# The router bias of a mixture-of-experts layer, as a one-row product on TensorE

## The edit

The bias no longer is added by VectorE. For each tile of 128 tokens TensorE first multiplies one row of ones (1 x 128) by one row of the bias (1 x 8) into the tile's columns of PSUM, and the logit product accumulates on it. VectorE's `max` and `max_index` read PSUM where they read the SBUF tile `logit`; `largest` runs where it ran, with no add ahead of it. The next writer of the bank waits for the indices where it waited for the add.

```diff
-            def logits(job):
+            def largest(job):
                 _, n, t0, t1, _ = job
                 dve.wait_ge(logit_mm, n + 1)
-                dve.wait_ge(s_rw, 32)
-                nc.vector.tensor_tensor(logit[:, t0:t1, :], columns(job, NE).rearrange("p (t n) -> p t n", n=NE),
-                                        rb[:, None, :].broadcast_to([P, t1 - t0, NE]), ALU.add).then_inc(logit_ok, 1)
-
-            def largest(job):
-                _, n, t0, t1, _ = job
-                dve.wait_ge(logit_ok, n + 1)
                 for t in range(t0, t1):
-                    last = nc.vector.max(top[:, t, :], logit[:, t, :])
+                    last = nc.vector.max(top[:, t, :], columns(job, NE)[:, (t - t0) * NE:(t - t0 + 1) * NE])
                 last.then_inc(top_ok, 1)
...
-                    last = nc.vector.max_index(top_i[:, t, :], top[:, t, :], logit[:, t, :])
+                    last = nc.vector.max_index(top_i[:, t, :], top[:, t, :], columns(job, NE)[:, (t - t0) * NE:(t - t0 + 1) * NE])
                 last.then_inc(topi_ok, 1)
...
-                elif now == (2, 3, 0):
-                    logits(done)
                 elif now == (2, 3, 1):
                     largest(done)
...
             for job in LAST_JOBS:
-                logits(job)
                 largest(job)
...
                 elif what == "logit":
                     pe.wait_ge(s_rw, 32)
+                    pe.wait_ge(consts_ok, 5)
                     pe.wait_ge(h2T_ok, n + 1)
                     for t in range(t0, t1):
-                        last = mm(ps[:, bank, t * NE:(t + 1) * NE], h2T[:, t * P:(t + 1) * P], rwT[:, :], start=True, stop=True)
+                        mm(ps[:, bank, t * NE:(t + 1) * NE], ones_f[0:1, :], rb[0:1, :], start=True, stop=False)
+                        last = mm(ps[:, bank, t * NE:(t + 1) * NE], h2T[:, t * P:(t + 1) * P], rwT[:, :],
+                                  start=False, stop=True)
                     last.then_inc(logit_mm, 1)
...
                             elif (g, t) == (3, 0):
-                                pe.wait_ge(logit_ok, b)
+                                pe.wait_ge(topi_ok, b)
                             post_step(JOBS[b - 1], POST[g, t])
...
             for job in LAST_JOBS:
-                pe.wait_ge(logit_ok, job[1] + 1)
+                pe.wait_ge(topi_ok, job[1] + 1)
                 post_step(job, "place")
```

More of the change, by code:

```diff
@@ L157, in adaln_moe_program @@
         h2T = sb("h2T", [P, S])
-        logit = sb("logit", [P, TB, NE])
         top = sb("top", [P, TB, NE])
@@ L270, in adaln_moe_program @@
             sem(n) for n in ("max_t", "out_t", "attn_t", "wo_mm", "h2_t", "logit_mm", "place_mm"))
-        mpart_hi, mpart_ok, logit_ok = (sem(n) for n in ("mpart_hi", "mpart_ok", "logit_ok"))
+        mpart_hi, mpart_ok = (sem(n) for n in ("mpart_hi", "mpart_ok"))
         attn_rec, attn_ok, attnT_ok, x1_ok, stats2_ok, mv2_ok, h2T_ok, h2_scaled, h2_ok, token_ok = (
```

## The program it belongs to

```python
h = _layernorm(x, axis=-1) * (1 + cb) + sb
x_flat = h.reshape(N, D)                       # N = 4 * 512 tokens, D = 128
router_logits = x_flat @ router_w.T + router_b # 8 logits for each token
top_vals, top_ids = jax.lax.top_k(router_logits, 2)
top_probs = jax.nn.softmax(top_vals, axis=-1)
```

## The kernel as it stood

| what | value |
|---|---|
| median of 3 runs | 294.65 us (294.53 to 296.06) |
| the profiled execution | 296.39 us, span 294.6 us |
| granted TensorE clock, mean of the span | 0.966 |
| TensorE matmul busy | 254.3 us (86%) |
| VectorE busy | 222.9 us (76%) |
| ScalarE busy | 182.4 us (62%) |
| GpSimd busy | 135.9 us (46%) |
| chain that ended last | PE 43%, DVE 22%, issue 12%, POOL 8%, ACT 7%, DMA 6% |

### Profiler output for the unedited kernel

The page is one execution under the profiler, slowest core; times in us unless marked ns, Lnnn a source line. Parts: engine busy times, 40 slices in busy tenths (PEclk is TensorE's granted clock), DMA queues, the critical chain, the costliest instruction groups (busy, mean ns, idle before and its releaser), DMA issues.

```text
span 294.6 us, 6141 instructions
## 1 busy us (share of the span) xinstructions
PE 254.3 (86%) x2155; PEld 119.9 (41%) x2155; DVE 222.9 (76%) x489; ACT 182.4 (62%) x345; POOL 135.9 (46%) x200
## 2 busy tenths in 40 slices
PE   7987889999999999999999999999978796999100
PEld 7443333322323333333323323323328696899100
DVE  4885899999999998999898999898315710465146
ACT  2557539899898797888798878688871300323000
POOL 7148699991049050364024077013178571166600
PEclk9999999999999999999999999999999997999855
DMA  7466753134541234363225437000000004011183
GB/s 205 111 176 170 197 151 95 62 132 139 183 125 55 81 130 124 134 173 142 62 59 148 129 102 220 5 3 1 4 8 21 0 17 122 27 45 44 50 304 123
DMA packets 26429, 30.05 MB, mean 102 GB/s; under 512 B 5077, under 2 KB 19859, under 8 KB 26272
## 3 DMA queue, kind: packets, MB, share of 16 engines
q1 hardware_dynamic: 22496, 25.60, 29.2%
q0 software_dynamic: 1536, 2.05, 2.3%
q10 hardware_dynamic: 2368, 2.02, 2.1%
HBM read 16.16 MB, written 14.52 MB: 104 GB/s over the span
## 4 chain that ended last, share of the span: by engine, by line
PE 43%; DVE 22%; issue 12%; POOL 8%; ACT 7%; DMA 6%; POOLq 1%; SPq 1%; ACTq 0%; DVEq 0%
PE ps L1438 14%; DVE neg_max L964 12%; PE ps L1424 10%; PE ps L1409 6%; POOL choice_rows L652 4%; POOL slot_rows L620 3%; ACT probs L806 3%; PE ps L1365 2%; DMA k_op<-k_stack 1%; PE ps L1478 1%; PE ps L1607 1%; DMA qk<-choice_rows 1%; PE ps L1451 1%; DMA x_sb<-in_L_attn_x 1%; PE ps L1465 1%
## 5 line engine op out<-in xcount | busy, mean ns | idle before, releaser
L964 DVE TENSOR_REDUCE neg_max<-ps 128x2 f32<-128x1024 f32 x128 | 151.3, 1218 | 7.4 <-PE ps L1409 6.4
L806 ACT ACTIVATE probs<-ps 128x512 f32<-128x512 f32 x232 | 126.3, 595 | 25.5 <-PE ps L1424 23.2
L1424 PE MATMUL ps<-q_op,k_op 56*128 56x512 bf16 x256 | 85.0, 384 | 1.2 <-ACT probs L806 0.9
L1438 PE MATMUL ps<-probs,v_op 128*32 128x256 f32 x1024 | 81.6, 391 | 2.9 <-ACT oT L739 1.5
L1409 PE MATMUL ps<-k_op,q_op 54*128 54x512 bf16 x256 | 70.3, 382 | 1.6 <-DMA k_op<-k_stack 1.0
L1424 PEld LDWEIGHTS ps<-q_op,k_op 56*128 56x128 bf16 x256 | 21.0, 93 | 61.5 <-ACT probs L806 43.7
L620 POOL DMA_INDIRECT slot_rows<-routed,dest x32 | 31.8, 993 | 13.5 <-issue 10.1
L1438 PEld LDWEIGHTS ps<-probs,v_op 128*32 128x32 f32 x1024 | 20.4, 108 | 39.3 <-issue 34.9
L1365 PE MATMUL ps<-ident 128*128 128x128 f32 x218 | 29.6, 292 | 4.3 <-DMA slot_rows<-routed,dest 2.2
L1365 PEld LDWEIGHTS ps<-ident 128*128 128x128 f32 x218 | 26.6, 151 | 6.8 <-issue 3.8
L652 POOL DMA_INDIRECT choice_rows<-qk_rest,back x16 | 15.6, 973 | 18.4 <-DVE slot_w L1258 15.3
(11 more groups left out here) (179 smaller groups left out, 296.1 us busy)
## 6 DMA issues: line engine op xcount, KB each, us to landing
q_op<-q_stack SPq DMA_DIRECT2D x32, 108.0 KB
k_op<-k_stack SPq DMA_DIRECT2D x32, 108.0 KB
choice_rows<-sq SPq DMA_DIRECT2D x4, 512.0 KB
q_stack<-qk_part SPq DMA_DIRECT2D x4, 384.0 KB, 2.6
k_stack<-qk_part SPq DMA_DIRECT2D x4, 384.0 KB, 2.7
slot_rows<-xn SPq DMA_DIRECT2D x2, 528.0 KB, 5.5
probs<-slot_rows SPq DMA_DIRECT2D x8, 132.0 KB, 2.8
x_sb<-in_L_attn_x SPq DMA_DIRECT2D x4, 256.0 KB, 4.4
```

The costliest lines, as they stand in the source:

```text
L806: nc.scalar.activation(probs[:, t % 2, h, :], ps[:, key_bank(n)[0], :], ACT.Exp).then_inc(exp_ok, 1)
L964: nc.vector.tensor_reduce(out=neg_max[:, n // PT % 2, n % PT:QT:PT], in_=ps[:, bank:bank + 2, :], axis=AX.X, op=ALU.max, negate=True).then ...
L1424: mm(ps[:, bank, :], k_op[rows, g, h, t * P:(t + 1) * P], q_op[rows, g, h, :], start=True, stop=True).then_inc(key_mm, 1)
L1438: last = mm(ps[32 * h:32 * h + 32, PV_BANK, cols], v_op[:, g, t, h, :], probs[:, t % 2, h, cols], start=(t == 0 and u % 2 == 0 and piece = ...
```

## Forecast, written ahead of the run

TensorE, VectorE and ScalarE were taken to go nearly in step in the loop, with little slack. Loop 2.4 us plus tail 0.3 us gave +2.7 us, 297.35; some recovery made it 297.0 us, between 295.3 and 298.2.

## On the chip

Slower: a run takes 3.0% more time than it did.

The kernel became slower: 303.98 us (303.75 to 304.35, 4 runs) against 295.31 us (4 runs beside it), a ratio of 1.0295 with a 95% interval of 1.0258 to 1.0332. The profiled execution has a span of 302.0 us against 294.6 us, and a mean granted TensorE clock of 0.945 against 0.966.

What follows compares the result with a forecast made beforehand.

Steps and rivals of the forecast that it cites:

- the 0.8 us forecast: Attention loop: each of three jobs loses 1.00 us on TensorE and wins 0.20 us on VectorE, 2.4 us together.
- Where it acts, and which way: Attention loop: the waits run through TensorE's logit products, then VectorE; added products lengthen them, ScalarE already starting 1.24 us late.
- The price of a one-row product: TensorE: same columns loaded and streamed as a logit product, so same price; 1.00 us for four tiles, 0.58 us for two.
- the sum: Whole kernel: 2.4 us lost in the loop and 0.3 us in the tail, together +2.7 us, with no clock term.
- The 0.20 us won by dropping the add on VectorE: Attention loop: one bias add per job leaves the chain of waits, winning 0.20 us each time.
- Reading the maxima from PSUM: VectorE's maxima: nothing added, as the removed add read PSUM too, in 0.17 us.
- The tail: After the loop: the first job's path to GpSimd's back-to-back scatters loses about 0.52 us and wins 0.21, so 0.3 us.
- the sentence that the second half's products finish long before they matter: Tail: second job's products finish long before VectorE comes to them; its 0.21 us is won off the path.
- The other side: Not slower if one-row products take almost no time: only removed adds count, 0.8 us less, 293.85 us; faster: chance 0.03.

## Afterwards

### Why the prediction was wrong

The main cause: the time went into TensorE, 8.7 us in all where 2.7 us were summed up. Each of the three jobs in the attention loop cost 2.4 to 2.6 us in place of the 0.8 us forecast. About 1.5 us of that is the products themselves; the rest, 0.85 to 1.04 us, is a half clock (1.2 in place of 2.4 GHz) of 3.4 us that followed each job. In the tail it was 1.7 us in place of 0.3 us. In the profiled executions these are 4.6, 2.8 and 1.7 us; 1.7 us was won elsewhere, most of it by a clock that did not fall in the block ahead of the experts, and so the spans differ by 7.4 us.

- **Where it acts, and which way.** Right. The loop runs on TensorE's time, and the added products lie on its path: the wait of ScalarE for scores at that step grew from 1.24 to 2.78 us. With one one-row product a job instead of four, a job cost 0.33 to 0.36 us, as long as TensorE was at it, and nothing came back in the loop.

- **The price of a one-row product, taken equal to that of a logit product.** Right for the product, wrong for the place. With all one-row products of a job ahead of its logit products, eight instructions took 0.98 us, the 1.00 us that had been forecast. In the change they alternate with products of 128 rows, and then a product, which is two instructions, takes 0.32 us; with the bias product spread over 128 rows, it took 0.22 us. What costs is the change of row count: an instruction started 0.11 to 0.13 us behind one of the same count and 0.18 to 0.19 us behind one of the other. So 16 instructions needed 2.53 us and not 2.0 us, and the products cost 1.5 us a job and not 1.0 us: with the same 16 instructions in two halves, 1.52 us was measured for a job after which the clock stayed. The Trainium skill, "TensorEngine Tiling (Array Packing)", section "Key Properties", says that a change of tiling mode drains TensorE. The trace agrees with it in that alternating costs and grouping costs little; no run here shows that one row and 128 rows are two such modes, nor a drain as such.

- **The clock, left out of the sum.** This is the step that failed most; the price of the alternation comes next. The granted clock was at 1.00 in the whole loop before, and the sum took it to stay there, without a reason. After, it fell to 0.50 after each job, and eight value instructions of a step took 1.01 us in place of 0.57 us. Two kernels give the price within one execution. With the bias product over 128 rows and each logit product made twice, the first job was followed by such a fall and cost 2.66 us, the second, of the same 24 instructions, was not and cost 1.82 us. With the bias product over 128 rows alone it was 2.00 us with a fall and 0.91 us without. Three falls at 0.85 to 1.04 us are 2.8 us of the 7.3 us that the three jobs lost. The Trainium skill, "TensorE: Matmul & The Clock Gate", section "What's actually happening", names these two levels and says that the gate follows recent activity of the engine; the two levels are what the rows show. TensorE shows as busy for the whole 8 us before the fall at 118.4 us, so idle time of the kind that a profile lists is not what lowered the clock just there.

- **What lowers it is settled in part.** Without added products, and with one one-row product a job, no job was followed by a fall. In the three kernels with 1.9 to 2.8 us of small products on end, all of 128 rows or with those of one row ahead of the others, one job in three was, and in the change, where 16 instructions alternate in 2.53 us, three in three. Splitting those 16 in two halves, one step apart, did not keep the clock: it fell for 3.4 us behind the first job and for 6.8 us from within the second, stayed after the third, and the times ran from 300.68 to 304.07 us. So one-row operands are no condition of a fall, and a longer stretch of products alone does not make one certain. Whether the alternation makes it likelier is not shown by one profiled execution of each kernel, and what decides between a fall and none stays open.

- **The 0.20 us won by dropping the add on VectorE.** Wrong in the loop: it was worth nothing. With the add and the one-row products both left out, the time was 1.0018 of before (0.9994 to 1.0043), and the stretch from job to job 46.59 against 46.57 us. VectorE was done with the maxima 0.2 us sooner, but its next row maximum waited for a query product on TensorE and started at 116.04 instead of 116.06 us. The chain before had named the add although this second wait for TensorE stood just behind it and hid all but 0.02 us of the gain. In the tail, where no such wait follows, leaving the add and the products out brought the first scatter 0.12 us closer. Reading the maxima from PSUM was rightly priced at nothing: a median of 157 against 152 ns.

- **The tail.** The path was right, the first half's destinations and then scatters back to back, but 0.3 us was 1.74 us. The longer time from h2T (the transposed tokens that the logits are made of) to the first maximum, 0.5 us more and forecast as 0.3 us, hardly counts: the mask that the place product (the count of places in the experts) reads started only 0.1 us later against h2T than before. Nearly all of it is a wait that the sum did not have: the second half's products stand ahead of the first half's place product on TensorE. At half clock they were done at 241.1 us, and the place product started 1.99 us after the mask's start in place of 0.28 us. So the sentence that the second half's products finish long before they matter looked at VectorE, and it was TensorE that they held up.

- **The other side.** The way to a time below that of before, one-row products that slip in at no time, has no support: even one such product a job cost 0.33 us of the loop each time, and 295.69 us in all against 294.75 us.

### What to carry to other kernels

In this kernel a tiny product on TensorE had the price of its instructions and its neighbours, not of its arithmetic: one with a broadcast operand for a whole job cost a fifth of four that alternate with products of another row count (0.33 against 1.52 us). Ahead of putting small products into a loop that runs on TensorE at full clock, ask what happens if the clock falls: here each fall took about 1 us, as much as the added products had been forecast to take. And an operation on a chain of waits is worth its time only up to the next wait for another engine; see what the following instruction waits for before its removal is counted.

### What the runs showed of the hardware that had not been expected

In the change the clock fell after each job with no idle time of TensorE in the profile in the 4.7 us or more ahead of it, 1.6, 0.5 and 0.2 us after the products of the three jobs had ended, and stayed low for 3.4 us each time, and for 6.8 us in the tail. The same instructions in the same execution were followed by a fall in one job and not in another. Float32 products over one row and over 128 rows took the same time among their like, 0.22 us for the two instructions of each, and 0.32 us where they alternated: from start to start, an instruction came 0.11 to 0.13 us behind one of the same row count and 0.18 to 0.19 us behind one of the other.
